# A graph and mixture-of-experts kernel: raw rows gathered first, expert tiles from eight queues, results scattered out at the end

## The edit

- The gathers of the first 12 groups (36 thirds) read the rows of x itself. VectorE takes the moments of the gathered rows and ScalarE normalises them in SBUF. The normalising of all rows (25 batches of 4 tiles) runs beside that, and the gathers from group 12 on read its result.
- The gathered rows lie in a ring of four thirds in place of one buffer for each third. One-hot matrices are 32 wide in place of 64, built by one instruction for each column; four quarters of a third are summed into four groups of 32 partitions.
- There are no segments. Each expert has one queue in DRAM; rows carry their own scale, gain and number. After 14 node tiles, a plan of eleven steps chooses each expert tile (105 in all), a full one of the expert used two tiles before if there is one, otherwise one of the longest queue. The schedule is a list of events, laid out by thirds.
- The result of an expert tile is formed in SBUF, held there, and scattered to the output by an indirect DMA after the last gather. Expert outputs and the rows after the first layer no longer go through DRAM.

```diff
-WIN = 64
-LAG = 2
+QWIN = 32
+TWIN = 96
+RAW_GROUPS = 12
+LAG_TILES = 14
+HOLD = 5
+RING = 4
...
+def visits_after(tiles, experts, n):
+    lag = LAG_TILES
+    late = tiles - 3
+    slack = experts - 1
+    turn = late - 4 * (lag - slack)
+    if n <= turn:
+        return max(0, n + 1 - lag)
+    return min(n + 1 - slack, turn + 1 - lag + -(-5 * (n - turn) // 4))
...
-            pool.memset(aggT[:, :, :], 0.0).then_inc(s_zero, 1)
-            for u in range(LN_BUFS):
-                pool.wait_ge(s_lnst[u], ln_stores(u))
-            pool.wait_ge(s_flag, 1)
...
+            def gather(t):
+                g, q, u, m = third(t)
+                if t == 0:
+                    pool.wait_ge(s_src[0], 16)
+                if t == 6:
+                    pool.wait_ge(s_src[1], 16)
+                if t >= RING:
+                    pool.wait_ge(s_mm[u], summed(t - RING))
+                for j in range(SUBS[q]):
+                    col = g * G + OFF[q] + j
+                    pool.indirect_dma_start(
+                        out=msg[:, m + j, :], out_offset=None, in_=x if t < RAW else ln_dram,
+                        in_offset=bass.IndirectOffsetOnAxis(ap=src_sb[:, col:col + 1], axis=0)).then_inc(s_msg[u], 16)
...
+            def output(v):
+                pool.wait_ge(s_z, v + 1)
+                pool.indirect_dma_start(
+                    out=out, out_offset=bass.IndirectOffsetOnAxis(ap=ids[:, v:v + 1], axis=0),
+                    in_=result(v), in_offset=None, bounds_check=N - 1, oob_is_err=False).then_inc(s_out, 16)
...
+            for t in range(T):
+                if t == RAW:
+                    general()
+                gather(t)
+                for n in routed.get(t, ()):
+                    if n < NT - 3:
+                        scatter(n)
+            stored = 0
+            for n, first in ((NT - 3, 10), (NT - 2, 8), (NT - 1, V)):
+                scatter(n)
+                while stored < V and first:
+                    output(stored)
+                    stored, first = stored + 1, first - 1
+            pool.wait_ge(s_out, 16 * V)
+            pool.wait_ge(s_redo, 2)
+            redo = pool.value_load(flag_i[0:1, 1:2], min_val=0, max_val=1)
...
-                for f, place, used in fins:
-                    r = rows_of(f)
-                    hold(pool, "pool", s_yidx, f + 1)
-                    if known(f):
-                        outputs_of(1 if it["source"] == 0 else S if it["source"] == 2 else S - 1)
-                    pool.indirect_dma_start(
-                        out=yg_at(place)[0:r, :], out_offset=None, in_=ybuf[it["source"]],
-                        in_offset=bass.IndirectOffsetOnAxis(ap=yidx[0:r, place:place + 1], axis=0)
-                    ).then_inc(s_yg[place], 16)
...
+            def normalize_messages(t):
+                g, q, u, m = third(t)
+                act.wait_ge(s_rawsc, t + 1)
+                for j in range(SUBS[q]):
+                    row = msg[:, m + j, :]
+                    last = nc.scalar.activation(row, row, ACT.Identity, bias=raw_small[:, t % 2, j, 9:10],
+                                                scale=raw_small[:, t % 2, j, 8:9])
+                last.then_inc(s_norm, 1)
...
+            def aggregate(t):
+                g, q, u, m = third(t)
+                if t < RAW:
+                    pe.wait_ge(s_norm, t + 1)
+                else:
+                    pe.wait_ge(s_msg[u], arrived(t))
+                pe.wait_ge(s_onehot, t + 1)
+                if t >= 2:
+                    pe.wait_ge(s_added, t - 1)
+                for i in range(QUARTERS[q][0]):
+                    for h in range(4):
+                        if i < QUARTERS[q][h]:
+                            j = m + QOFF[q][h] - OFF[q] + i
+                            last = nc.tensor.matmul(ps[h * QWIN:(h + 1) * QWIN, t % 2, 0:D], onehot[:, j, :],
+                                                    msg[:, j, :], start=i == 0, stop=i == QUARTERS[q][h] - 1)
+                            if i == QUARTERS[q][h] - 1:
+                                last.then_inc(s_mm[u], 1)
...
+            def message_moments(t):
+                g, q, u, m = third(t)
+                dve.wait_ge(s_msg[u], arrived(t))
+                if t >= 2:
+                    dve.wait_ge(s_norm, t - 1)
+                small = raw_small[:, t % 2, 0:SUBS[q], :]
+                for j in range(SUBS[q]):
+                    link.mark(dve.bn_stats(small[:, j, 0:6], msg[:, m + j, :]))
+                link.wait()
+                for j in range(SUBS[q]):
+                    last = dve.bn_aggr(small[:, j, 6:8], small[:, j, 0:6])
+                last.then_inc(s_rawmv, 1)
...
+            def prep(t):
+                if t >= T:
+                    return
+                g, q, u, m = third(t)
+                n, col = SUBS[q], g * G + OFF[q]
+                if t >= RING:
+                    dve.wait_ge(s_mm[u], summed(t - RING))
+                if t == 0:
+                    dve.wait_ge(s_wgt, 16)
+                for j in range(n):
+                    last = dve.tensor_scalar(onehot[:, m + j, :], iota[:, 0:QWIN], rel[:, col + j:col + j + 1],
+                                             wgt[:, col + j:col + j + 1], ALU.is_equal, ALU.mult)
...
-                dve.tensor_copy(idx[:, OFF[q]:OFF[q] + n], src_sb[:, bass.ds(col, n)]).then_inc(s_idx[q], 1)
-                hot = onehot[:, OFF[q]:OFF[q] + n, :]
-                dve.tensor_tensor(hot, iota.unsqueeze(1).to_broadcast([P, n, WIN]),
-                                  rel[:, bass.ds(col, n)].unsqueeze(2).to_broadcast([P, n, WIN]), ALU.is_equal
-                                  ).then_inc(s_eq, 1)
-                hold(dve, "dve", s_eq, a * 3 + q + 1)
-                dve.tensor_tensor(hot, hot, wgt[:, bass.ds(col, n)].unsqueeze(2).to_broadcast([P, n, WIN]),
-                                  ALU.mult).then_inc(s_onehot[q], 1)
...
-            def final(f, place, used):
-                r = rows_of(f)
-                hold(dve, "dve", s_yg[place], used * 16 + 16)
-                hold(dve, "dve", s_xg[place], used * 16 + 16)
-                dve.scalar_tensor_tensor(out=xg_at(place)[0:r, :], in0=yg_at(place)[0:r, :],
-                                         scalar=gain[0:r, bass.ds(f, 1)], in1=xg_at(place)[0:r, :],
-                                         op0=ALU.mult, op1=ALU.add).then_inc(s_fin, 1)
...
+            def plan(v):
+                avail, score, tmp = (pl[0:1, j * E8:(j + 1) * E8] for j in range(3))
+                most, enough = pl[0:1, 3 * E8:3 * E8 + 1], pl[0:1, 3 * E8 + 1:3 * E8 + 2]
+                picks = pl[0:1, 3 * E8 + 2:3 * E8 + 5]
+                hot, before = hots[0:1, v % 3, :], hots[0:1, (v + 1) % 3, :]
+                link(dve.tensor_tensor(avail, seen[0:1, :], state[0:1, 0:E8], ALU.subtract))
...
+                link(dve.tensor_copy(plan_i[0:1, 4 * v:4 * v + 3], picks))
...
+            def combine(v):
+                row = hin[:, v % 2, :]
+                dve.wait_ge(s_hin[v % 2], weights_used(v))
+                link.mark(dve.tensor_copy(ids[:, v:v + 1], row[:, X_ID:X_ID + 1]))
+                dve.wait_ge(s_w2[v % 2], weights_used(v))
+                dve.wait_ge(s_l2, v + 1)
+                link(dve.tensor_tensor(tbuf[:, :], ps[:, Y, 0:D], b2_at(v % 2), ALU.add))
+                dve.wait_ge(s_n1, min(v + 1, NT))
+                link(dve.scalar_tensor_tensor(out=result(v), in0=tbuf[:, :], scalar=row[:, X_GAIN:X_GAIN + 1],
+                                              in1=row[:, 0:D], op0=ALU.mult, op1=ALU.add, accum_out=fin[:, v:v + 1]))
+                dve.sem_inc(s_z, 1)
```

More of the change, by code:

```diff
@@ L24 @@
 FLT_MAX = 3.4028234663852886e38
[L25 to L38, removed]
+RAW_GROUPS = 12
+LN_TILES = 4
+LN_BUFS = 5
+LAG_TILES = 14
+HOLD = 5
+ROW = 260
+X_NMR, X_RSTD, X_GAIN, X_ID = 256, 257, 258, 259
+NOBODY = 1 << 20
+RING = 4
+PADS = 384
+GWIN = 197
+BIG = 1e5
+POOL_LAG = 2
+FLAG_AT = 6
+DVE_ZERO = 11000
+C_IDENT, C_TRI, C_IOTA = 0, 128, 256
+C_RANK, C_QROW, C_TIE, C_PMOD, C_PID, C_ALL = 456, 464, 472, 480, 481, 482
 def capacity_of(tokens, experts):
@@ L65, in buffer_of @@
[L65 to L167, removed]
@@ new lines, in schedule_of, with once, plan, rest @@
+def schedule_of(tiles, experts, tokens):
+    thirds = 3 * tiles
+    raw = 3 * RAW_GROUPS
+    events = []
+    batches = -(-tokens // (P * LN_TILES))
+    node_at, t = {}, raw
+    for n in range(tiles - 2):
+        t = max(t + 2, 3 * (n + 2))
+        node_at[n] = t
+    starts = {t: n for n, t in node_at.items()}
+    full = visits_after(tiles, experts, tiles - 3)
+    visits = full + (tokens - P * full - experts) // P + experts
+    plan_at, after, ready = {}, {}, 0
+    for n in range(tiles - 2):
+        while ready < visits_after(tiles, experts, n):
+            plan_at.setdefault(node_at[n] + 4, []).append(ready)
+            after[ready] = n
+            ready += 1
+    assert ready == full
+    done, queue, pending = set(), [], []
```

(271 more changed lines are left out.)

1580 lines of the change are left out of this document (616 added, 964 removed).

## What the kernel has to compute

```python
def gnn(features, src, dst, w, W, b):
    msgs = features[src] * w[:, None]
    return segment_sum(msgs, dst, 12500) @ W.T + b

def ffn(x, gate_w, gate_b, w1, b1, w2, b2):          # 8 experts, 256 -> 1024 -> 256
    probs = softmax(x @ gate_w + gate_b)
    idx, prb = argmax(probs), max(probs)
    pos = position of each token among those of its expert
    kept = pos < ceil(1.25 * 12500 / 8)
    y = relu(x @ w1[idx] + b1[idx]) @ w2[idx] + b2[idx]
    return nan_to_num(y * prb * kept)

x = x + gnn(layernorm(x), src, dst, w, W, b)
x = x + ffn(layernorm(x), ...)
```

## The kernel as it stood

| what | value |
|---|---|
| time, median of 3 runs | 2694.51 us (2691.34 to 2696.41) |
| the profiled execution's own time | 2699.82 us |
| its span | 2697.8 us |
| GpSimd busy | 1822.4 us, 68% |
| TensorE matmul busy | 1910.5 us, 71% |
| VectorE busy | 1157.6 us, 43% |
| ScalarE busy | 853.0 us, 32% |
| DMA traffic | 444.34 MB, mean 165 GB/s |
| indirect gathers of edge rows | 1,666, 963 ns busy each |
| mean granted TensorE clock | 0.822 of full speed |

### Its profile

How to read it: one execution, slowest core, us unless ns; L and a number is a source line. 1 busy time by engine, 2 the same in 40 slices (tenths; PEclk the granted TensorE clock), 3 DMA queues, 4 the chain that set the end, 5 groups by cost and what they waited for, 6 DMA issues and landing times. The chain is left out here.

```text
span 2697.8 us, 41267 instructions
## 1 busy us (share of the span) xinstructions
PE 1910.5 (71%) x11208; PEld 1430.3 (53%) x11208; DVE 1157.6 (43%) x4700; ACT 853.0 (32%) x2232; POOL 1822.4 (68%) x1867
## 2 busy tenths in 40 slices
PE   0045556666568888888678888887688888849992
PEld 0023333333346666666466666665467666638882
DVE  6524443443454444444444444444544444442222
ACT  2502221222223333333233333333233333314443
POOL 3077777777777777777777777777777777722333
PEclk9976665555569898988689889898798999969996
DMA  5733333333366464455465644654665446447775
GB/s 202 263 109 115 116 116 115 117 116 116 116 203 198 132 198 130 132 194 163 132 231 167 197 130 132 196 165 124 213 195 198 138 143 207 142 110 248 241 270 155
DMA packets 207538, 444.34 MB, mean 165 GB/s; under 512 B 48332, under 2 KB 133572, under 8 KB 197372
## 3 DMA queue, kind: packets, MB, share of 16 engines
q0 software_dynamic: 89376, 244.09, 30.7%
q1 hardware_dynamic: 84744, 156.38, 16.9%
q10 hardware_dynamic: 33172, 41.08, 4.2%
HBM read 374.71 MB, written 72.43 MB: 166 GB/s over the span
## 5 line engine op out<-in xcount | busy, mean ns | idle before, releaser
L707 POOL DMA_INDIRECT msg<-normed,idx x1666 | 1604.1, 963 | 613.4 <-issue 507.3
L939 PE MATMUL ps_agg<-msg,onehot 128*64 128x256 f32 x3332 | 611.2, 499 | 501.1 <-DMA msg<-normed,idx 458.6
L939 PEld LDWEIGHTS ps_agg<-msg,onehot 128*64 128x64 f32 x3332 | 288.0, 171 | 718.9 <-DMA msg<-normed,idx 540.4
L999 PE MATMUL ps_h<-hTf,wsl 128*128 128x128 f32 x3776 | 473.4, 286 | 3.9 <-DVE hTf L1283 3.9
L999 PEld LDWEIGHTS ps_h<-hTf,wsl 128*128 128x128 f32 x3776 | 459.4, 202 | 25.4 <-issue 18.7
L1011 PE MATMUL ps_y<-wsl,hmid 128*128 128x256 f32 x1888 | 444.6, 390 | 5.3 <-ACT hmid L810 5.3
L1011 PEld LDWEIGHTS ps_y<-wsl,hmid 128*128 128x128 f32 x1888 | 362.0, 197 | 54.9 <-issue 7.3
L1216 DVE TENSOR_TENSOR aggT<-aggT,ps_agg 128x128 f32 x588 | 169.6, 288 | 488.8 <-PE ps_agg L948 253.5
L810 ACT ACTIVATE hmid<-ps_h,wsl 128x128 f32<-128x128 f32 x944 | 268.3, 370 | 311.7 <-PE ps_h L999 305.9
L846 ACT COPY pairs<-ps_agg 128x256 f32<-128x256 f32 x294 | 107.9, 367 | 655.6 <-PE ps_agg L939 655.3
L1193 DVE COPY idx<-src_sb 128x6 int32<-128x6 int32 (+1 forms) x297 | 68.4, 230 | 422.4 <-PE ps_agg L939 415.7
(11 more groups left out here) (130 smaller groups left out, 1501.8 us busy)
## 6 DMA issues: line engine op xcount, KB each, us to landing
wsl<-in_w SPq DMA_DIRECT2D x72, 1024.0 KB
msg<-normed,idx POOLq DMA_INDIRECT x1666
hin<-rows_by_expert SPq DMA_DIRECT2D x118, 128.0 KB
expert_outputs<-yrow ACTq DMA_DIRECT2D x118, 128.0 KB, 2.5
xt<-in_x SPq DMA_DIRECT2D x97, 128.0 KB
x_after_gnn<-xt SPq DMA_DIRECT2D x97, 128.0 KB
aggT<-x_after_gnn SPq DMA_DIRECT2D x97, 128.0 KB, 3.8
out_x<-aggT ACTq DMA_DIRECT2D x97, 128.0 KB, 2.9
```

The costliest lines, as they stand in the source:

```text
L707: pool.indirect_dma_start(out=msg[:, j, :], out_offset=None, in_=ln_dram, in_offset=bass.IndirectOffsetOnAxis(ap=idx[:, j:j + 1], axis=0)) ...
L939: ins = nc.tensor.matmul(ps_agg[h * WIN:(h + 1) * WIN, q % 2, 0:D], onehot[:, j, :], msg[:, j, :], start=i == 0, stop=i == HALVES[q][h] - 1)
L999: last = nc.tensor.matmul(ps_h[:, c, :], w1_at(b)[:, q, c * P:(c + 1) * P], hTf[:, q, :], start=q == 0, stop=q == KD - 1)
```

## Timing with the edit

The kernel now needs 2.5% less time.

The changed kernel takes 2627.02 us, median of 4 runs (2623.18 to 2632.05), against 2695.46 us for the kernel before: a ratio of 0.9746, 95% interval 0.9723 to 0.9769. It is faster, but by 68 us where some 225 were forecast, and the time lies above the range given, 2,400 to 2,560 us.

The account below looks back on a forecast made before the run. The prediction took GpSimd, issuing indirect transfers one after the other, to bound the kernel. Its terms were 2,270 us to the last transfers + 15 for TensorE + 141 for open expert tiles + 45 for the end, about 2,470 us, range 2,400 to 2,560.

Parts of the forecast that it names:

- The floor of GpSimd's transfers stays: Long middle: GpSimd still issues 1,666 gathers and 98 scatters one after the other at 1.27 us, about 2,240 us.
- Raw groups under the normalisation: Front: the first 204 gathers move under the normalisation, ending near 295 us, 35 us after what GpSimd alone would need.
- The last gather near 2,285 us: End of the middle: remaining 1,462 gathers and 95 scatters take 1,975 us, to about 2,270 us, plus 15 us.
- The 15 us allowed for TensorE: Middle: 15 us added where the order asks for a node tile and an expert tile in every two thirds.
- 19 tiles at 7.4 us a tile in the last stage: After the last gather: some 19 of 105 expert tiles open, at the old tail's rate together 141 us.
- 45 us for weights, last nodes and the last scatter: Last stage: last nodes, reloading weights for eight part-filled tiles beside output traffic, and the last scatter add 45 us.
- 105 output scatters, 133 us, hide under the expert tiles: Last stage: the 105 output scatters, 133 us, mostly hide under the open expert tiles and the closing work.
- The rival, VectorE as the pace-setter at 9 us a third: Gathers: VectorE's one-hots, plans and waits set the pace, 294 thirds at 9 us, 2,850 us; chance of slower 0.04.

## Afterwards

### Why the prediction was right in its direction and wrong in its size

The change makes the kernel faster, 2695 to 2627 us, because the gathers start 125 us earlier. It makes it faster by only 68 us because the last sixteen expert tiles, all computed after the last gather, take 15.3 us each, twice what TensorE needs: with only two buffers for a tile's rows, loaded behind the weights, every tile waits for a row load that can't start before the result two tiles earlier. That is the main cause of the outcome, and it is shown: with the load put ahead of the second weights alone the kernel takes 2542.5 us, 85 us less, and with a third row buffer besides (and a shorter plan buffer, to make room) 2492.9 us, 134 us less.

- **The floor of GpSimd's transfers stays: right.** The prediction said that 1,666 gathers and 98 scatters at 1.27 us each pace the long middle. They do; in the undisturbed stretches a gather starts every 1.25 us, and between first and last gather lie 2233.5 us before and 2280.1 us after.
- **Raw groups under the normalisation: right, to a few microseconds.** The gathers of raw rows were to end near 295 us with 35 us of waiting. The first gather of normalised rows starts at 287.4 us and GpSimd waited 33.0 us for TensorE's sums. What was to start some 40 us in was the first sum (36.2 us); the first gather starts at 2.9 us. The busy sums were put too high: neighbouring instructions of one engine overlap in the trace, so that the moments of 98 row tiles kept VectorE busy for 33.4 + 8.1 us before, 0.42 us a tile and not 0.56, and ScalarE's normalising came to 148 us where 177 were given. VectorE was busy for 224.8 of the first 290 us. Which engine made the sums late was not tested, so the 35 us are a good estimate and no more.
- **The last gather near 2,285 us: right** (2283.0 us), but for another reason in part. The 15 us allowed for TensorE weren't used: GpSimd never waited for a sum after 290 us. It waited 38.5 us for the slots of scatters instead (the places in the experts' queues, worked out by VectorE), at most 4.6 us at a time. These 38.5 us were balanced by transfers slightly quicker than 1.27 us, so that the sum met the time partly by luck.
- **19 tiles at 7.4 us a tile in the last stage: this step failed.** There were 21, and the last sixteen took 15.3 us each. The rate was carried over from the old last stage, where TensorE hardly waited for rows: 30.3 us in all, 23.5 of them before the first tile behind the last nodes. There the rows of a tile were asked for as soon as the rows two tiles before had been turned on TensorE (a turn at 2440.3 us, the next rows asked for at 2441.2 us, the turned tile's own result at 2452.3 us), since only normalised rows were stored and the sum with them was formed later. In the changed kernel the rows stay in their buffer until the result is formed from them, at the very end of the tile, so with the same two buffers the rows are asked for more than a tile's work later. I read the new result step and the two buffers in the diff and priced neither. For the last sixteen tiles that is 16 x (15.3 - 7.4) = 126 us of the 155 us that the stage is longer than forecast (341 against 186 us). The rate itself was a little low even for the old stage: between its results at 2437.0 and 2650.4 us lie 27 tiles of 7.9 us. The 7.4 us came from dividing by 48 instructions a tile, where a tile has 50 with the turn of its rows. The old stage's waits for rows stand in this row of the kernel before, taken from 2360 us on (busy us, mean ns, then the idle time before it and what ended it):

```profile
L990 PE MATMUL ps_in<-cst,hin 128*128 128x128 f32 x58 | 11.8, 286 | 30.3 <-DMA hin<-rows_by_expert 30.3
```

- **45 us for weights, last nodes and the last scatter: too little.** Outside the last sixteen tiles the stage holds 96 us: 3 us to the first result, 78 us for the four tiles among the last nodes, 14 us after the last result. The forecast had 67 us for it, three tiles and the 45 us; the 29 us left of the miss are here, 15 of them the two tiles not counted. The loads of weights cost little by themselves: with three row buffers the kernel gains only 11 us when they are left out. With two it gains 51 us, since there the rows wait behind them.
- **105 output scatters, 133 us, hide under the expert tiles: right.** After the last tile's result at 2609.9 us one scatter is left; the span ends at 2624.0 us.
- **The rival, VectorE as the pace-setter at 9 us a third: it didn't come about.** VectorE was busy for 51% of the span; a third took 7.7 us on average (258 thirds from 287.4 to 2283.0 us), and GpSimd kept 160 instructions in 200 us in the undisturbed stretches.

The measured chain of one tile adds up as follows, in the changed kernel at 2460 to 2475 us: result 1.0 us, SyncE up to the issue of the rows 3.0 us, load 4.2 us, norm, turn, relu and issue 1.8 us, layer 2 5.1 to 6.0 us, together 15 to 16 us. Without weights the load is 2.1 us and a tile 12.8 us. With the rows asked for ahead of the second weights a tile is 10.9 us. With the third buffer besides it is 7.6 us, and without weights as well 7.2 us, which is TensorE's own time: 3.6 us for layer 1, 0.2 us for the turn, 3.5 us for layer 2.

The clock was a consequence. In the changed kernel's last stage the granted clock was 0.78, a mix of its two levels, 1.2 and 2.4 GHz, and layer 2 took 5.0 to 6.5 us in all but the last of the sixteen tiles, after TensorE had stood idle for some 5 us; with the third buffer the clock was 1.00 and it took 3.5 to 3.7 us. So by estimate from these durations some 2 us of the 7.7 lost in each tile came only because TensorE had waited for rows. With the weights left out and two buffers TensorE stood idle for only 2.3 to 2.8 us before the turn, and the clock was no higher: 0.74 to 0.76 from 2400 to 2540 us, with 6.2 to 6.5 us for layer 2. The Trainium skill, "TensorE: Matmul & The Clock Gate", Part 1, names these two states and says that the engine's recent activity chooses between them. By that rule, the clock returns once the waits are gone, and the runs agree, with 0.78 in the one kernel and 1.00 in the other.

The Trainium skill's page "DMA: Bandwidth & Descriptors" (Anatomy of one DMA) puts a transfer at a fixed part of about 2.0 us and a part by bytes, for the path of GpSimd; an estimate from it for 130 KB is 2.3 us. The row loads here go by SyncE's queue and took 1.9 to 2.4 us where no weights were loaded, close to it. Issued 1.4 to 1.7 us behind the 1,152 KB of second weights they took 5.2 to 5.4 us while output scatters ran back to back, and 3.9 to 4.4 us after that. Put ahead of the second weights they took 3.5 to 4.6 us up to 2430 us, where those scatters end, and 2.0 to 2.8 us from 2442 us on. The measurement decides: what is in flight beside a small load, and what was asked for just before it, counted for more here than its size.

### What to carry to other kernels

When a rate is carried over from an old stage to a new one, look up what frees each buffer in both: a buffer held until the end of a tile needs one more copy than one freed at its beginning, or its load becomes part of the chain. (The third buffer was measured on top of the reordered load only, where it brought 50 of the 134 us.) The Trainium skill's first page, "Trainium Kernel Development and Optimization" (Best Practices), advises double buffering to overlap DMA with compute; here two buffers weren't enough: a tile took 15.3 us, 10.9 us with two buffers and the load issued first, and 7.6 us with three and the load issued first. And a small load on which an engine waits goes ahead of large ones in the issuing queue, which cost nothing and brought 85 us here.

### What the runs showed that was not expected

- In the last stage two small changes of order and buffering were worth 134 us, twice the 68 us of the whole change, though no engine was busy for more than two thirds of that stage.
- With the waits gone, the DMA engines moved 338 GB/s over 122 us at a busy share of 0.89, against 166 GB/s before the fix and 256 GB/s in the old last stage, and TensorE lost only some 0.4 us a tile to it (7.6 against 7.2 us without weights). The loss lies where the output scatters run beside the weights: 7.9 us a tile up to 2429 us, 7.3 us after. So the traffic was no limit at 166 GB/s, and a slight one at 338.
- A one-hot instruction of 32 columns takes 323 ns for one column of edges, and the 1,666 of them, which overlap in part, keep VectorE busy for 379 us; before, two instructions of 539 and 529 ns for six columns cost 317 us in all. Halving the width saved VectorE nothing, since one instruction a column costs more than it saves.
